# Dispatch copies one tile ahead of their scatter, and routing one step earlier, in a decoder layer with a mixture of experts

### What does this kernel compute?

```python
x = x + mamba(layernorm(x))                       # scan over 1024 steps, 16 states
x = x + cross_attention(layernorm(x), ctx)        # 16 heads, 64 keys
xf = layernorm(x)
shared = silu(xf @ sh_gate_w) * (xf @ sh_up_w) @ sh_down_w
scores = sigmoid(xf @ router_w.T); sb = scores + e_bias
grp  = top_k(sb by 8 groups of 8, 2).sum          # the 4 best groups stay
topk = top_k(sb within those groups, 8)
w    = scores[topk] / (scores[topk].sum + 1e-20)
for each pair (token, expert): o = (silu(xf @ gate_w[e]) * (xf @ up_w[e])) @ down_w[e]
x = x + shared + sum over the token's 8 experts of w * o
```

### Which lines change?

Every part of the routing from the normalisation on has an offset smaller by one; the moments and their root (R_ROOT) stay at 6. The steps with a dispatch are now 15, 16, 17, 19, ... (those with i % 4 == 2 left out) instead of 16, 17, 18, 20, ... (i % 4 == 3 left out), up to step 33, and then every second step from 34 on. That makes 15 tiles before step 34 instead of 14, and the last dispatch step is 66 instead of 68. In step SENT[j] ScalarE's copy and VectorE's places are those of tile j + 1 (those of tile 0 are made in step SENT[0] too); the scatters of tile j stay in step SENT[j], and there are still three row buffers.

```diff
-        R_ROOT, R_NORM, R_TURN, R_LOGITS, R_GROUPS, R_ORDER, R_CHOOSE, R_RANK, R_SLOTS, R_WEIGHTS = 6, 8, 9, 10, 11, 12, 13, 14, 15, 18
-        SENT = [i for i in range(R_SLOTS + 1, S_STEP) if i % QT != 3]
+        R_ROOT, R_NORM, R_TURN, R_LOGITS, R_GROUPS, R_ORDER, R_CHOOSE, R_RANK, R_SLOTS, R_WEIGHTS = 6, 7, 8, 9, 10, 11, 12, 13, 14, 17
+        SENT = [i for i in range(R_SLOTS + 1, S_STEP) if i % QT != 2]
         SENT += [S_STEP + 2 * n for n in range(TILES - len(SENT))]
...
-                if sent_at(i) is not None:
-                    d_copies(sent_at(i))
+                if i == SENT[0]:
+                    d_copies(0)
+                if sent_at(i) is not None and sent_at(i) + 1 < TILES:
+                    d_copies(sent_at(i) + 1)
...
-                if sent_at(i) is not None:
-                    d_places(sent_at(i))
+                if i == SENT[0]:
+                    d_places(0)
+                if sent_at(i) is not None and sent_at(i) + 1 < TILES:
+                    d_places(sent_at(i) + 1)
```

### Where does the old version spend its time?

How to read it: one execution, slowest core, us unless ns; L and a number is a source line. 1 busy time by engine, 2 the same in 40 slices (tenths; PEclk the granted TensorE clock), 3 DMA queues, 4 the chain that set the end, 5 groups by cost and what they waited for, 6 DMA issues and landing times.

```text
span 2292.3 us, 40975 instructions
## 1 busy us (share of the span) xinstructions
PE 1914.6 (84%) x9016; PEld 1282.5 (56%) x9017; DVE 1694.3 (74%) x3756; ACT 1179.0 (51%) x2134; POOL 1223.6 (53%) x905
## 2 busy tenths in 40 slices
PE   6993789898998988998989879985999998999700
PEld 2331446555555655666877645554777766777500
DVE  5796999999998999975698866212666655665488
ACT  3676677686776867764666642322333332333200
POOL 0000888786877879751136765664555554555400
PEclk9996899999999999999998879997999998999855
DMA  4244322312132121319942252224676667555487
GB/s 137 118 168 189 106 78 68 97 47 97 43 100 84 57 98 47 97 54 330 339 160 80 93 166 76 95 97 145 184 213 172 193 200 211 172 150 149 166 312 281
DMA packets 167590, 324.91 MB, mean 142 GB/s; under 512 B 21667, under 2 KB 112805, under 8 KB 156453
## 3 DMA queue, kind: packets, MB, share of 16 engines
q1 hardware_dynamic: 88260, 168.14, 22.8%
q10 hardware_dynamic: 51552, 78.65, 11.9%
q0 software_dynamic: 27648, 76.58, 9.1%
HBM read 173.61 MB, written 149.69 MB: 141 GB/s over the span
## 4 chain that ended last, share of the span: by engine, by line
PE 55%; DVE 20%; issue 9%; ACT 6%; DMA 5%; POOL 2%; ACTq 1%; DVEq 1%; SPq 0%; POOLq 0%
PE psum L1304 12%; DVE arena L1485 8%; PE psum L1316 7%; PE psum L1059 6%; PE psum L1026 5%; PE psum L1242 3%; PE psum L1297 3%; DMA arena<-d_outs 3%; PE psum L967 2%; DVE arena L1502 2%; PE psum L970 2%; ACT arena L726 2%; PE psum L1075 2%; PE psum L1310 2%; ACT psum L753 2%
## 5 line engine op out<-in xcount | busy, mean ns | idle before, releaser
L1485 DVE TENSOR_TENSOR_SCAN arena<-psum,arena 128x512 f32<-128x512 f32 x512 | 622.1, 1265 | 39.9 <-ACT psum L753 32.0
L598 POOL TENSOR_TENSOR arena<-arena 128x2048 f32<-128x2048 f32 x128 | 580.5, 4536 | 0.1
L636 POOL DMA_INDIRECT d_outs<-arena x320 | 307.0, 960 | 293.5 <-DVE arena L1818 194.8
L753 ACT ACTIVATE psum<-arena,a_neg 128x512 f32 (+1 forms) x512 | 350.4, 689 | 127.0 <-DVE arena L1485 123.4
L1026 PEld LDWEIGHTS psum<-s_ident,arena 128*128 128x128 f32 x2048 | 244.9, 145 | 304.2 <-ACT arena L726 115.1
L1059 PE MATMUL psum<-arena,s_ident 128*128 128x512 f32 x768 | 407.7, 614 | 0.0
L1026 PE MATMUL psum<-s_ident,arena 128*128 128x128 f32 x2048 | 314.6, 285 | 72.1 <-ACT arena L726 54.7
L1304 PE MATMUL psum<-arena 128*128 x1280 | 336.6, 386 | 13.3 <-DMA arena<-in_experts 11.4
L629 POOL DMA_INDIRECT d_rows<-arena,s_ct x256 | 248.2, 970 | 134.2 <-issue 82.5
L726 ACT ACTIVATE arena<-psum,s_ct 128x512 f32<-128x512 f32 x384 | 259.3, 676 | 53.4 <-PE psum L1026 40.7
L1809 DVE TENSOR_TENSOR arena<-arena,psum 128x128 f32<-128x128 f32 x320 | 92.1, 288 | 205.7 <-ACT arena L900 205.7
(11 more groups left out here) (210 smaller groups left out, 2801.0 us busy)
## 6 DMA issues: line engine op xcount, KB each, us to landing
d_rows<-arena SPq DMA_DIRECT2D x40, 1056.0 KB, 12.3
arena<-d_rows ACTq DMA_DIRECT2D x320, 132.0 KB, 2.3
arena<-d_bc SPq DMA_DIRECT2D x128, 256.0 KB, 3.2
arena<-d_outs ACTq DMA_DIRECT2D x32, 1024.0 KB, 7.2
arena<-in_experts SPq DMA_DIRECT2D x64, 384.0 KB
arena<-d_delta SPq DMA_DIRECT2D x9, 1024.0 KB, 4.8
arena<-d_xc SPq DMA_DIRECT2D x9, 1024.0 KB, 8.0
arena<-d_sz SPq DMA_DIRECT2D x9, 1024.0 KB, 7.1
```

Source lines behind the costliest of these rows:

```text
L598: nc.gpsimd.tensor_tensor(c_dbx[:, n % 2, :].rearrange("p (g t) -> p g t", g=DG), c_u[:, c % 2, :].rearrange("p (g t) -> p g t", g=DG), b, ...
L636: pool.indirect_dma_start(d_outs, bass.IndirectOffsetOnAxis(ap=e_idx[b], axis=0), e_o[b], None).then_inc(e_st[b], 16)
L753: nc.scalar.activation(psum[:, DA + g % DA_BANKS, :], c_delta[:, c % 2, g * CHUNK:(g + 1) * CHUNK], ACT.Exp, scale=a_neg[:, g, n:n + 1]).t ...
L1485: nc.vector.tensor_tensor_scan(c_h[:, n % HSLOTS, g, :], psum[:, DA + g % DA_BANKS, :], c_dbx[:, n % 2, g * CHUNK:(g + 1) * CHUNK], c_carr ...
```

### How long did it take before?

| | before |
|---|---|
| median of three | 2288.6 us |
| the profiled execution, its span | 2294.24 us, 2292.3 us |
| TensorE (matmul) busy | 1914.6 us (84%) |
| VectorE busy | 1694.3 us (74%) |
| ScalarE busy | 1179.0 us (51%) |
| GpSimd busy | 1223.6 us (53%) |
| scatters into d_rows (L629), 256 | 248.2 us busy, 960 to 970 ns each, 134.2 us idle before them |
| mean granted clock of TensorE | 0.922 of full speed |

### What was expected?

The prediction took GpSimd's last scatter to set the experts' start, with TensorE waiting 30.1 us. It summed 19.5 us from the tail and 1.5 us net from attention to 21 us, forecasting 2267.5 us, range 2256 to 2280.

### Did it help?

Run time went down by 1.2%.

| | before | after |
|---|---|---|
| median | 2288.5 us | 2261.2 us |
| ratio, 95% interval | | 0.9881 [0.9868, 0.9893] |
| profiled execution, span | 2292.3 us | 2257.5 us |
| ScalarE instructions, busy | 2134, 1179.0 us | 2140, 1185.1 us |
| GpSimd idle before scatters (L629) | 134.2 us | 104.2 us |

The kernel became 27 us faster; 2267.5 us were forecast, in a range from 2256 to 2280.

The account below looks back on a forecast made before the run.

Parts of the forecast that it names:

- The tail: End of GpSimd's scatters: last scatter at about 1544.5 instead of 1564, taking 19.5 us off the path.
- GpSimd's last scatter: Before the routed experts: it sets their start, while TensorE stands still for 30.1 us.
- the copy of tile 31 in step 64: End of the scatters: made four steps of 5.7 us after step 60, about 1535, and the tile's first scatter goes out then.
- the end of TensorE's own work: Before the routed experts: about 25 us ahead of GpSimd's last scatter; the 30.1 us wait leaves room for the gain.
- The attention stage: Cross attention with routing, steps up to 33: shorter long steps less added table loads and routing, 1.5 us net gain.
- VectorE's moments: Attention stage, one step in four: 1.4 us ahead of pages and weights; moving them saves up to 1.4 us in about six rounds.
- the extra table loads: ScalarE, attention stage: sigmoid and square root in different steps cost one more load a round, mostly in idle time.
- the shift by one: Attention stage: one more step of routing lies there, counted against the gain within the 1.5 us net.
- The rival: Routing rounds: copies wait for three row buffers, 3 to 4 us lost in each of eight rounds, 2296 us; slower 0.03.

### Why was the prediction right, and which of its steps missed?

**Main cause, shown.** The routed experts start when the last of 32 tiles has been scattered. A tile is sent in three moves: ScalarE copies its rows in some step of the program, VectorE writes its places, and GpSimd sends eight scatters. When the copy that is made in step 60 was there, GpSimd had five tiles left in the kernel before (27 to 31), and the change leaves three (29 to 31): one less because every tile's dispatch sits one place earlier in the list of steps, one less because the copy is made one tile ahead. A tile takes eight times 0.96 + 0.30 us, 10.1 us. TensorE's wait before the experts fell from 30.1 to 7.8 us, and the stretch from the last gate activation of the shared expert to the first routed rows from 38.7 to 16.5 us: 22.3 us. The halves were run apart. The new offsets and dispatch steps alone left the stretch at 26.6 us (kernel 2273.6 us), the copies ahead alone at 26.6 us too (2280.6 us), and the changed kernel with only its last four tiles copied late at 26.5 us (2270.9 us). So two tiles make about 20.2 us. The remaining 2.1 us are a pause of GpSimd inside tile 27 (2.39 us after its first scatter, where 0.30 is usual). Before, tile 27 opens the tail, and the pause is part of it. After, the same pause is still there at 1481.47, but ahead of the last wait for a copy, and costs nothing. What makes the pause is not known.

**The tail, predicted at 19.5 us, measured 22.3.** The prediction took GpSimd's last scatter as what sets the start of the experts, and that was right: of TensorE's wait of 30.1 us there were 7.8 left. The term was 2.8 us too small. The prediction let the new tail be set by the copy of tile 31 in step 64, four even steps of 5.74 us after step 60, 23 us. Steps are not even: one in four holds the down projection and takes 10.8 us, the others 3.4 or 5.3 (one 10.3 near the end), and from step 60 to 64 it is 20.6 us. GpSimd needs 20.2 us for the two tiles in between. So copy and scatters arrived together: the copy of tile 31 ended at 1520.42, and GpSimd went over to tile 31 at 1521.32 without a wait. Had that one copy come earlier, GpSimd's own pace would have set the same end. The prediction also put the end of TensorE's own work about 25 us ahead of the last scatter; by the trace it was 22.4 us (1541.6 and 1564.0), which still covered the gain.

**The attention stage, predicted at -1.5 us net, measured -5.3.** The prediction said that VectorE's moments (mean and variance of a chunk), standing in one step with two other blocks of the routing, make one step in four long, and that moving them apart takes up to 1.4 us off each of about six rounds. This step missed, though the time that it gave came out near. With the moments alone moved to the next step, in the kernel before, the kernel took 2283.2 us against 2289.8, 7 us less where 8 were expected. But most of the long step's gain was lost again in its neighbours: in one round it fell from 11.7 to 9.7 us, and the round of four steps took 37.6 us as before; the round ahead of that fell from 39.0 to 37.0, others rose. Over the 31 steps from first to last softmax 1.5 us were gained. The rest came behind them, 2.7 us from there to the first gate, and 5.1 us in the first twelve steps of the shared stage, which the prediction had not counted. The time was near its mark by luck. The prediction also said that the extra table loads would mostly fall into ScalarE's idle time, and no loss from them showed: six more instructions, 6.1 us more busy time. Nor do the parts add up. Against before, the attention stage was 1.7 us shorter with the new offsets alone, 7.1 us longer with the copies ahead alone, and 5.3 us shorter with both, 10.7 us less than the sum of the two. TensorE runs the same 1616 matmul instructions there in each, and was busy with them for 264.1 us before, 270.0 with the copies ahead alone and 259.0 after, at a granted clock of 0.91, 0.90 and 0.94 of full speed. So most of the 5.3 us are shorter busy time of TensorE, which goes with the clock. Why the clock differs, and so the cause of this part, stays open.

**The shared stage, given no term in the prediction: its sum stayed the same, its parts did not.** From its first gate to its last it took 191.9 us before and 192.0 us after, and this hides two changes that cancel by luck. Its first twelve steps, 34 to 46, became 10.5 us shorter; that comes with the new offsets (71.7 us with them alone), and moving the moments alone in the kernel before gave about half of it (77.1 us against 82.2). And step 46 to 47 became 11.2 us longer. The tables that close the routing follow the last chunk's weights, 12 us of VectorE in one block. They used to run in step 46, whose down projection needs nothing of VectorE that stands behind them. The shift by one put them into step 45, ahead of the product of gate and up projection that this down projection waits for, and TensorE stood still for 9.4 us. With the tables alone back in step 46 the kernel took 2252.3 us, 8.9 us less than the changed kernel. The step of the prediction that failed is that it priced the shift by one only by the amount of work in each stage, not by what the largest part would stand in front of. The Trainium skill, Perfetto Trace Analysis, section Tensor Engine Instruction, says that VectorE, ScalarE and GpSimd are strict first-in first-out; the trace agrees: the product (L1768) started at 1409.72, at the end of the block of tables, although its gate activation had started at 1397.77 and taken 0.60 us.

**The rival, that three row buffers would hold up ScalarE and VectorE.** The fear was that a copy made one tile ahead waits for the buffer of the tile three before it. It did not happen: in the kernel after no instruction waited for a scatter to free its buffer; before, there were 2.3 and 1.6 us of such waits. GpSimd sent tiles at a nearly even 10.1 to 12 us from 1169 to 1384 us, and at that pace the buffer was free again in time.

### What carries over to other kernels?

When an engine of its own pace (here GpSimd's scatters, 10.1 us a tile) ends a stage, count the pieces that are left from the last time it had to wait for its input; here every piece more that was sent by then was worth one piece's time, as long as the later inputs arrived in time (the last copy came just in time), and earlier in the stage the same lead brought nothing of that size. Before shifting a chain of parts by a step, list the largest block of each in-order engine and what stands right behind it in the new step: one block of 12 us in the wrong one of four steps cost 9 us, a third of what the change gained. Measure each kind of step in the trace instead of an average one where they alternate between 3.4 and 10.8 us. And look at the whole round before crediting a shorter step: in one round here the long step lost 2 us and the round nothing.

### What was not expected of the hardware?

- A scatter of 128 rows costs GpSimd 0.96 us, with 0.30 us between two of them, and lands 2.4 us after it is issued. The 0.96 us hardly changed in any run (medians of 960 to 963 ns), so the end could be counted in scatters. The Trainium skill, Perfetto Trace Analysis, section DMA Instruction — SWDGE, says that the profile's end of such an instruction is that of writing the descriptors and not that of moving the data; the trace agrees that the row ends before the data has landed, with 2.4 us from issue to landing beside 0.96 us in the row.
- The granted clock over the attention stage went from 0.90 to 0.94 of full speed among kernels with the same 1616 matmul instructions there and the other engines' work in another order. In one long step of it the clock was 0.71 before and 0.61 with the copies ahead alone, and the same 36 matmul instructions were busy for 9.13 and 10.74 us. The cause stays open.
